# Attention stage of an audio-tower kernel: third batch's query and key projection moved among the gates, output-bias addition moved later on GpSimd, squares and query copies swapped

## The edit

The projection of batch 2's queries and keys moves on TensorE from the end of the prologue to behind gate 6 of 16; ScalarE's copies of it move to behind its gate 6, and its second parts to behind gate 9. On GpSimd the split of batch 2 goes ahead of the split of batch 0's first maxima. GpSimd's addition of the output bias to H (`add_bout`, four operations) moves within step 0 from behind the split of the second half's maxima to the end of that step, so it stands ahead of step 1's `split_max`. In the slots of ScalarE, `head_squares` goes from 9 to 8, and `q_take` from 8 to 9. Three waits of TensorE on bank 7 are named anew to fit.

```diff
--- before.py
+++ after.py
@@ -524,8 +524,8 @@
 
 
             SLOT = {"turn second half": 2, "keys": 4, "queries": 7, "values": 14, "variances": 10, "expansion": 12, "turn first half": 11,
-                    "output": 15, "second half copied": 3, "keys copied": 5, "queries copied": 8, "keys second": 12, "queries second": 14,
-                    "values copied": 15, "inverse 1": 4, "squares": 9, "rstd": 11, "inverse 0": 13, "first half copied": 12,
+                    "output": 15, "second half copied": 3, "keys copied": 5, "queries copied": 9, "keys second": 12, "queries second": 14,
+                    "values copied": 15, "inverse 1": 4, "squares": 8, "rstd": 11, "inverse 0": 13, "first half copied": 12,
                     "spread 1": 2, "scale 1": 5, "spread 0": 10, "head norm": 13, "scale 0": 15, "residual": 0}
             HALF = SH // 2
 
@@ -666,7 +666,7 @@
             def _(pe):
                 def project_q(t):
 
-                    after(pe, max_copied, max(1, t.n * 2 - 4) if isinstance(t.n, int) and t.n >= 2 else t.n * 2 - 4)
+                    after(pe, max_copied, t.n * 2 - 4)
                     after(pe, q_taken, t.n)
                     for m in range(2):
                         for s in range(3):
@@ -687,7 +687,7 @@
                 def project_v(t):
 
                     if isinstance(t.n, int) and t.n == 0:
-                        pe.wait_ge(q_taken, 2)
+                        pe.wait_ge(q_taken, 3)
                     else:
                         pe.wait_ge(max_copied, t.n * 2 + 1)
                     for j in range(2):
@@ -700,7 +700,7 @@
 
                     first = isinstance(t.n, int) and t.n == 0
                     if (g == 0) == first:
-                        pe.wait_ge((q_taken, v_copied)[g == 0], (3, 1)[g == 0])
+                        pe.wait_ge((max_copied, v_copied)[g == 0], 1)
                     elif g == 0:
                         pe.wait_ge(q_taken, upto(t.n + 3))
                     else:
@@ -781,6 +781,9 @@
                         for s in range(3):
                             mm = nc.tensor.matmul(bank, WS[:, s, 768 + 128 * half:896 + 128 * half], XT[:, s // 2, part], start=(s == 0), stop=(s == 2))
                         mm.then_inc(gates_done, 1)
+                        if n == GATES_AHEAD - 4:
+                            project_q(Signal(0, 2))
+                            project_k(Signal(0, 2))
                         if n == GATES_AHEAD + 3:
                             project_v(Signal(0, 0))
                         if n == GATES_AHEAD + 4:
@@ -788,8 +791,6 @@
                             turn_maxes(Signal(0, 0), 0)
                     for s in range(2 * (GATES - GATES_AHEAD), SH):
                         scores(Signal(0, 0), s)
-                    project_q(Signal(0, 2))
-                    project_k(Signal(0, 2))
 
                     pe.wait_ge(gates_used, GATES)
 
@@ -901,15 +902,17 @@
                         half, part, bank = gate_place(n)
                         act.wait_ge(gates_done, n + 1)
                         nc.scalar.activation(SG[:, half, part], bank, ACT.Sigmoid, bias=BG[:, half:half + 1]).then_inc(gates_used, 1)
+                        if n == GATES_AHEAD - 4:
+                            q_take(Signal(0, 2))
+                            k_take(Signal(0, 2))
+                        if n == GATES_AHEAD - 1:
+                            second(Signal(0, 2), 0, q_left, q_second)
+                            second(Signal(0, 2), 1, k_left, k_second)
                         if n == GATES_AHEAD + 3:
                             v_copy(Signal(0, 0))
                         if n == GATES_AHEAD + 4:
                             max_copy(Signal(0, 0), 0)
                     nc.scalar.preload_act_table_set("natural_log_exp_and_others")
-                    q_take(Signal(0, 2))
-                    k_take(Signal(0, 2))
-                    second(Signal(0, 2), 0, q_left, q_second)
-                    second(Signal(0, 2), 1, k_left, k_second)
 
                 def step(b, front, stacks, nxt, tail):
                     for s in range(SH):
@@ -1029,8 +1032,8 @@
                                                *(KS[p][STACK:STACK + MAXROWS, :, :] for p in range(2)))):
                         nc.gpsimd.memset(where, 1.0).then_inc(ones_made, 1)
                         pool.wait_ge(ones_made, n + 1)
+                    split(pool, nc.gpsimd, Signal(0, 2))
                     split_max(pool, nc.gpsimd, first_chain, Signal(0, 0), 0, pool_passed)
-                    split(pool, nc.gpsimd, Signal(0, 2))
 
                 def add_bout():
 
@@ -1063,8 +1066,6 @@
                     if tail:
                         join(b.next(-1), 0)
                     coming = b.next(3)
-                    if front and isinstance(b.n, int) and b.n == 0:
-                        add_bout()
                     if tail:
                         join(b.next(-1), 1)
                     if nxt:
@@ -1074,6 +1075,8 @@
                         left(pool, nc.gpsimd, coming, 0, q_taken, q_left)
                         third(pool, nc.gpsimd, coming, 1, k_second, k_parts)
                         third(pool, nc.gpsimd, coming, 0, q_second, q_parts)
+                    if front and isinstance(b.n, int) and b.n == 0:
+                        add_bout()
                     if front and isinstance(b.n, int) and b.n == 1:
                         split_later_weights(range(0, 2))
                     if not front and nxt and stacks:
```

## What the kernel has to compute

```python
q = x @ Wq
kv = x @ Wkv
k, v = jnp.split(kv, 2, axis=-1)
q = q.reshape(b, n, 2 * H, DH).transpose(0, 2, 1, 3) * scale
k = k.reshape(b, n, 2 * H, DH).transpose(0, 2, 1, 3)
v = v.reshape(b, n, H, 2 * DH).transpose(0, 2, 1, 3)
attn = jax.nn.softmax(jnp.einsum('bhid,bhjd->bhij', q, k), axis=-1)
attn = attn.reshape(b, H, 2, n, n)
attn = attn[:, :, 0] - lam * attn[:, :, 1]
out = jnp.einsum('bhij,bhjd->bhid', attn, v)
mu = jnp.mean(out, axis=-1, keepdims=True)
var = jnp.var(out, axis=-1, keepdims=True)
out = (out - mu) * jax.lax.rsqrt(var + LN_EPS) * ln_gamma + ln_beta
out = out * (1.0 - LAMBDA_INIT)
out = out.transpose(0, 2, 1, 3).reshape(b, n, H * 2 * DH)
out = out * jax.nn.sigmoid(x @ Wg + bg)
return out @ Wout + bout
```

## Where the time went without the edit

| | |
|---|---|
| Median of 3 runs | 674.04 us (673.92 to 680.65) |
| Profiled execution | 675.52 us, its span 673.7 us |
| PE busy | 508.2 us, 75% |
| DVE busy | 451.6 us, 67% |
| ACT busy | 444.9 us, 66% |
| POOL busy | 207.7 us, 31% |
| 74.5 us to 90.3 us | gates, with the scores and maxima of batch 0 |
| 96.2 us | first exponential of the first step |
| 200 us to 260 us | PE busy 56.35 of 60.00 us, DVE 46.67, ACT 52.40, POOL 29.54 |

### Profiler output for the unedited kernel

The page is one execution under the profiler, slowest core; times in us unless marked ns, Lnnn a source line. Parts: engine busy times, 40 slices in busy tenths (PEclk is TensorE's granted clock), DMA queues, the critical chain, the costliest instruction groups (busy, mean ns, idle before and its releaser), DMA issues. The chain is left out here.

```text
span 673.7 us, 13436 instructions
## 1 busy us (share of the span) xinstructions
PE 508.2 (75%) x4149; PEld 340.0 (50%) x4151; DVE 451.6 (67%) x882; ACT 444.9 (66%) x920; POOL 207.7 (31%) x320
## 2 busy tenths in 40 slices
PE   3604769969999999999999953849605778797996
PEld 2403335536665655666655522728404446575674
DVE  0887457737777777877777634675697677947344
ACT  1676868848888888888887863527533345664563
POOL 0401346464455454554446220220114011100000
PEclk9756889969999999999999985659955987999998
DMA  9000664435444445554454001000025111000000
GB/s 149 0 0 2 176 152 109 113 89 126 132 120 115 125 118 141 142 141 118 121 135 104 3 2 29 1 0 1 5 37 116 40 31 41 20 13 11 11 12 16
DMA packets 63240, 47.40 MB, mean 70 GB/s; under 512 B 28439, under 2 KB 56802, under 8 KB 63074
## 3 DMA queue, kind: packets, MB, share of 16 engines
q1 hardware_dynamic: 61802, 46.33, 28.2%
q10 hardware_dynamic: 1400, 0.59, 0.4%
HBM read 30.78 MB, written 15.72 MB: 69 GB/s over the span
## 5 line engine op out<-in xcount | busy, mean ns | idle before, releaser
L968 DVE TENSOR_REDUCE NM<-PS 128x2 f32<-128x510 f32 x256 | 166.6, 683 | 85.4 <-PE PS L744 84.3
L884 ACT ACTIVATE EX<-PS 128x512 f32<-128x512 f32 x256 | 147.8, 594 | 50.4 <-PE PS L753 50.1
L753 PE MATMUL PS<-QS,KS 99*128 99x256 bf16 x512 | 100.2, 278 | 10.6 <-ACT EX L884 5.4
L744 PE MATMUL PS<-KS,QS 96*128 96x255 bf16 x512 | 99.5, 276 | 3.0 <-DVE NM L968 2.1
L766 PE MATMUL PS<-EX,V 128*32 128x256 f32 (+1 forms) x1024 | 69.5, 389 | 0.3 <-ACT EX L884 0.3
L753 PEld LDWEIGHTS PS<-QS,KS 99*128 99x128 bf16 x512 | 41.0, 100 | 54.0 <-ACT EX L884 23.9
L744 PEld LDWEIGHTS PS<-KS,QS 96*128 96x128 bf16 x512 | 47.5, 99 | 17.6 <-DVE NM L968 8.5
L576 POOL TENSOR_TENSOR QP<-QR,QP 128x512 bf16<-128x512 f32 x28 | 32.5, 1162 | 70.6 <-ACT QP L854 70.6
L1055 POOL TENSOR_SCALAR AH<-AH,LS 128x256 f32<-128x256 f32 x32 | 29.6, 924 | 55.3 <-DVE AH L978 55.2
L766 PEld LDWEIGHTS PS<-EX,V 128*32 128x32 f32 (+1 forms) x1024 | 27.0, 110 | 25.3 <-issue 13.7
L2159 DVE TENSOR_TENSOR WM<-PS,G 128x640 f32<-128x640 f32 x16 | 13.2, 823 | 37.5 <-PE PS L1837 37.5
(11 more groups left out here) (300 smaller groups left out, 1133.6 us busy)
## 6 DMA issues: line engine op xcount, KB each, us to landing
parts_scratch<-QP SPq DMA_DIRECT2D x32, 384.0 KB, 2.8
QS<-parts_scratch SPq DMA_DIRECT2D x32, 192.0 KB, 3.3
KS<-parts_scratch SPq DMA_DIRECT2D x32, 192.0 KB, 3.4
QS<-parts_scratch SPq DMA_DIRECT2D x32, 128.0 KB, 3.1
KS<-parts_scratch SPq DMA_DIRECT2D x32, 128.0 KB, 3.2
QS<-parts_scratch SPq DMA_DIRECT2D x32, 64.0 KB, 3.2
KS<-parts_scratch SPq DMA_DIRECT2D x32, 64.0 KB, 3.1
WF<-k SPq DMA_DIRECT2D x2, 657.0 KB, 6.6
```

What stands on the lines that cost most here:

```text
L744: mm = nc.tensor.matmul(PS[:, s % 2, NTP * j:NTP * j + NT], QS[t.p][0:STACK, s, TP * j:TP * j + TP], KS[t.p][0:STACK, s, 0:NT], start=True ...
L753: mm = nc.tensor.matmul(PS[:, 2 + s % 2, NTP * j:NTP * j + NTP], KS[t.p][:, ORDER[s], TP * j:TP * j + TP], QS[t.p][:, ORDER[s], :], start= ...
L884: nc.scalar.activation(EX[s // 4 % 2][:, s % 4].rearrange("p j t -> p (j t)"), PS[:, 2 + s % 2, :], ACT.Exp).then_inc(exps_ready, 1)
L968: nc.vector.tensor_reduce(NM[:, s, :], PS[:, s % 2, :].rearrange("p (j k) -> p j k", j=2)[:, :, 0:NT], AX.X, ALU.max, negate=True).then_in ...
```

## Forecast, written ahead of the run

TensorE was taken as nearly full in steady steps, with ScalarE's and GpSimd's list order setting the prologue and first steps. 674 - 6 (prologue) + 6 (bias) - 7 (squares) = 667 us, range 661 to 672 us.

## On the chip

The kernel now needs 1.4% less time.

The changed kernel takes 666.96 us (median of 4 runs, 666.6 to 668.1) against 674.67 us before, measured beside it. The ratio is 0.9864, with a 95% interval of 0.9823 to 0.9905: it is faster by about 1.4%. The profiled execution of the changed kernel took 668.1 us, its span 666.3 us (673.7 us before).

The account below looks back on a forecast made before the run.

Parts of the forecast that it names:

- The prologue: Prologue: batch 2's work moved among the gates fills idle ScalarE and GpSimd time, gaining 6 us by mid step 0.
- The bias: GpSimd's 4.93 us addition directly ahead of step 1's maxima split idles TensorE: 5 us plus 1 us for the clock lost.
- The squares: In 12 steps, TensorE's variance matmuls no longer wait 0.6 us for squares taken one slot earlier: 7 us gained.

## Looking back

### Why the prediction was right, and which of its terms were off

**The outcome.** The prediction was 667 us, the sum of a gain in the prologue (6 us), a loss through the bias addition (6 us) and a gain through the squares (7 us). The kernel took 666.96 us. The main cause of the measured gain is the swap of the squares and the query copies on ScalarE: with that swap alone the kernel took 665.55 us against 676.19 us beside it, and the attention grew 9.9 us shorter, where the whole change made it 10.5 us shorter. The two other parts work against each other: the earlier projection alone measured 672.19 us, a gain of 4.0 us, and the later bias addition alone 682.5 us, a loss of 6.3 us. The length of the attention is read here from the start of ScalarE's last copy of the turned row maxima, a copy that it makes twice in each step. A step handles one of the 16 batches, in 16 slots.

**The prologue: about right.** The step was that batch 2's copies stand between the table load and the first exponential, and that its split on GpSimd holds up the turn of the second maxima. The turn is TensorE's transposition of these row maxima. Both delays went: the first exponential started at 93.16 us instead of 96.24 us and the turn at 94.80 us instead of 99.04 us (predicted: near 93.5 and 95). Two estimates below the sum held too: the extra projection delayed the gates (ScalarE's table load behind them starts 1.23 us later, estimated 1.3), and since TensorE did not pause, its clock stayed up, which makes 4.2 us at the turn into 6.3 us by slot 12 of step 0. Before the change TensorE idled 3.13 us ahead of its matmuls at 96.87 us, the granted clock was 0.50 from 96.5 to 103.3 us, and the pair of matmuls behind the turn took 0.61 us:

```profile
99.34 0.61 PE L753 MATMUL PS<-QS,KS 99*128 99x256 bf16 x2
```

After the change the granted clock was 1.00 from 94.0 to 104.0 us, and this pair took 0.39 us. With the projection, copies and split moved alone the attention was 5.6 us shorter at its end.

**The bias: right in place, and in size by the end of its step.** The step was that 4.93 us of GpSimd work directly ahead of the split of maxima stop TensorE in slot 2 of step 1. The wait measured 4.55 us, and matmul pairs took 0.61 instead of 0.39 us behind it. The gain of 6.3 us was down to 0.7 us by the end of that step. Alone, the part made the attention 7.05 us longer. In the changed kernel it cost less: against the same kernel with the addition left in its old place (660.28 us, GpSimd idle for 0.58 us behind the addition) it was 6.3 us behind at the end of step 1 and 4.6 us behind at the end of the attention, mostly because the slow clock behind a later pause (in step 2) was shorter, 3.4 us instead of 6.2 us. So the three parts measured alone (9.9 and 5.6 us gained, 7.05 us lost, 8.4 us in all) do not add up to the 10.5 us of the whole. GpSimd takes its list in order here: VectorE had the last of the maxima ready at 107.99 us, but the addition starts at 108.46 us and lasts 4.94 us, and the split of the maxima follows at 113.34 us with no idle time between. The Trainium skill, page "PSUM — Partial Sum Buffer", section "Engine vs sequencer instructions", calls the queues of ScalarE, VectorE and GpSimd "strict FIFO". This trace agrees.

**The squares: right mechanism, term too small.** The step was that TensorE's variance matmuls wait for the squares, which ScalarE takes behind two copies of queries. It counted 0.6 us of waiting in each of 12 steps, 7.5 us, and took 7. With the swap this wait is gone, and measured were 9.9 us with the swap alone. The waits were 11 and not 12: in step 12 the kernel before does not wait there. The 0.63 us that the profile prints as idle runs from the modelled end of the scores' matmuls to the start of the variance's. Undisturbed, the variance starts before that modelled end: 0.23 us behind the start of the scores, whose pair is shown as 0.38 us long. From start to start the wait cost 1.01 less 0.23, that is 0.78 us in the step read, and 8.5 us over the 11 steps. The Trainium skill says of this in "Perfetto Trace Analysis", section "Tensor Engine Instruction (MATMUL, LD_WEIGHTS)", that the end of a matmul in the profile is estimated and not observed. The trace agrees: undisturbed, the variance starts 0.15 us ahead of the end shown for the scores. Most of what lies between these 8.5 us and the 9.9 us is a shorter spell of half clock in step 2 (3.4 us instead of 6.3 us), which the prediction did not have.

**What came back later, and was not in the sum.** The attention ended 10.6 us earlier, the span 7.4 us: 3.2 us were lost in the stages behind it, which the change does not touch. The windows view of the last stretch, from 199.5 us behind the last copy of maxima to the end, in the kernel before and after (us, busy of PE, PEld, DVE, ACT, POOL with counts, granted clock, DMA share, GB/s):

```profile
585.00:673.70 88.70, 75.55 (x595) 53.01 (x595) 45.30 (x80) 48.88 (x121) 1.16 (x1) 0.94 0.06 12
```

```profile
574.40:666.30 91.90, 78.21 (x595) 54.35 (x595) 45.72 (x83) 48.99 (x121) 1.16 (x1) 0.91 0.05 11
```

Where this stretch begins the changed kernel was 0.5 us behind, counted from the last copy, and at its end 3.2 us, at a lower granted clock (0.91 instead of 0.94 of full speed). In the kernel before TensorE's clock was at half twice for 3.4 us, around 590 and 624 us:

```profile
588.10:591.50 3.40, 3.20 (x12) 1.43 (x13) 2.87 (x10) 2.12 (x6) 0.00 (x0) 0.51 0.09 19
622.20:625.60 3.40, 3.40 (x18) 1.86 (x15) 0.53 (x3) 1.65 (x5) 0.00 (x0) 0.51 0.11 24
```

After the change it was at half twice for 6.8 us:

```profile
577.70:584.60 6.90, 6.35 (x30) 3.66 (x31) 3.23 (x10) 5.13 (x13) 1.16 (x1) 0.51 0.05 12
611.90:618.70 6.80, 5.89 (x24) 3.33 (x25) 2.18 (x8) 3.00 (x9) 0.00 (x0) 0.50 0.05 12
```

With the bias addition moved alone, which shifts these stages the other way, it was twice 6.8 us as well:

```profile
591.10:597.90 6.80, 5.12 (x20) 2.75 (x21) 4.32 (x11) 5.48 (x14) 0.56 (x1) 0.50 0.05 12
625.20:632.10 6.90, 5.32 (x22) 2.93 (x23) 2.82 (x9) 3.54 (x9) 0.00 (x0) 0.51 0.06 13
```

The exception is the one trace of the kernel before. In all five others both spells lasted 6.8 us, whichever part had been moved, and from the same ScalarE instruction (its squares at 579.67 us in the kernel before) to the end of the span they took 95.6 to 96.7 us, against 94.0 us before. So most of this loss goes with longer spells at half clock; what makes them longer or shorter stays open.

From the last copy of maxima to the end of the span the six traces took 288.2 us (before), 291.3 (after), 287.6 (swap alone), 289.8 (projection alone), 287.8 (bias alone) and 289.1 us (bias left in place). The three with the projection moved are the longest. Whether it has a share in that is not shown: there is one trace of each, and the kernel with the bias left in place, which has the projection moved, gained 15.9 us in the median time, no less than the 15.6 us by which its last copy came earlier.

So the hit at 667 us is in part luck. The attention became 10.5 us shorter where the sum had 7, and 3.2 us that were not in the sum came back behind it: two errors of about 3 us, of opposite sign. The four runs of the changed kernel alone spread from 666.6 to 668.1 us.

### What to carry to other kernels

Read what a wait of TensorE costs from start to start of its neighbours, undisturbed against disturbed, and not from the printed idle time: here 0.78 us against 0.63. Count the steps in which the wait occurs in the trace, here 11, and not those in which the code could have it. Work moved within an in-order engine costs by what stands directly behind it: the same 4.9 us of bias addition were free ahead of maxima that were not there yet, and cost 4.6 to 7 us of the attention ahead of maxima that another engine waited for. Where a change has several parts, sum them with their signs; one of these three was a loss, and leaving it out gave 660.28 us.

### What the runs showed of the hardware beyond what was expected

A pause of TensorE costs more than itself: 4.57 us of idle with the bias moved alone became 6.7 us within the step, since the granted clock behind it was at half (1.2 of 2.4 GHz) for 6.8 us. And how much of the slow clock followed the same pause differed: at the start of step 2, after 6.3 us of idle that all six kernels have, the clock stayed at half for 6.3 us before the change and for 3.4 us after it. In the other four traces it was 3.4 us (swap alone), 5.1 us (projection alone), 6.4 us (bias alone) and 6.2 us (bias left in place), so no part of the change sets it alone. In the changed kernel that step gained 2.2 us, of which about 0.8 us is the wait for the squares; the later steps up to 12 gained 0.3 to 1.2 us each.
